# Self-attention: weight split and tables moved inside the attention block, the first x loaded first

## The edit

The two setup blocks are gone; their work is done inside the attention block. SyncE loads x of batch 0 first, then the small inputs of the tables, the four slices of Wqkv, x of batch 1 and the four slices of Wo. The steps `sw n` (split slice n) and `se part` (tables) stand in `FIRST`, which every engine follows for its own share: Wqkv is split between the steps of x of batch 0, the tables are made after the split and ahead of the rotations, statistics and normalisation of batch 1 stand ahead of projections 4 and 5, and Wo is split last. ScalarE makes the decay of the first four heads, VectorE that of the other twelve after the fourth rotation, GpSimd masks them in the same order. The raw weights lie in the buffer of the probabilities, the tables' temporaries in q/k, rotation and turned-probability buffers. New waits, all on batch 0 alone, guard what the end of a block guarded. The arithmetic left out below is that of `attention_tables`, unchanged; the function itself is removed.

```diff
--- before.py
+++ after.py
@@ -128,96 +128,6 @@
                 dve.tensor_tensor(lo, raw[:, n % RING, 0:src.shape[-1]], bits(hi), ALU.subtract).then_inc(low_done, 1)
 
 
-def attention_tables(nc, theta_base, log_xi, pi_gate, e_gate, ident, cos, sin, decay, kpad):
...
 def self_attention(nc, ident, x, wqkv_t, wo_t, theta_base, log_xi, pi_gate, e_gate, x1, NB=BATCH):
 
     SCALE = 1.0 / math.sqrt(ADH)
@@ -241,10 +151,6 @@
         decay = sb("decay", [TQ, AH, SW])
 
         kpad = [pair(f"kpad{i}", [P, GH, SEQ]) for i in range(2)]
-
-        split_weights(nc, "a_w", [(wqkv_t[:, k, :], wqkv[0][:, k, :], wqkv[1][:, k, :]) for k in range(KD)]
-                      + [(wo_t[:, k, :], wo[0][:, k, :], wo[1][:, k, :]) for k in range(KD)])
-        attention_tables(nc, theta_base, log_xi, pi_gate, e_gate, ident, cos, sin, decay, kpad)
 
         xn = sb("xn", [TQ, NQ, D])
         stats = sb("stats", [TQ, NQ, 6])
@@ -258,7 +164,8 @@
         qk = [sb(f"qk{i}", [TQ, 2, NQ, D]) for i in range(2)]
         v = [sb(f"v{i}", [TQ, NQ, D]) for i in range(2)]
         qt_ = [pair(f"qt{i}", [P, SEQ]) for i in range(2)]
-        prob = [sb(f"prob{i}", [TQ, GH, SW]) for i in range(AG)]
+        prob_all = sb("prob", [P, AG, GH, SW])
+        prob = [prob_all[0:TQ, g, :, :] for g in range(AG)]
         neg_max = sb("neg_max", [TQ, NQ, GH])
         total = sb("total", [TQ, NQ, GH])
         inv_total = sb("inv_total", [TQ, NQ, GH])
@@ -266,6 +173,18 @@
         late = sb("late", [TQ, GH, TQ])
         attnt = [pair(f"attnt{i}", [P, AG, SEQ]) for i in range(2)]
         xres = sb("xres", [TQ, NQ, D])
+
+        base = sb("base", [TQ, NQ, ADH // 2])
+        gates, ex, inv = [sb(name, [TQ, 3, AH]) for name in ("gates", "ex", "inv")]
+        rate = sb("rate", [TQ, AH])
+
+        prob_flat = prob_all[:, :, :, :].rearrange("p g h c -> p (g h c)")
+        w_raw = [prob_flat[:, i * NW:(i + 1) * NW] for i in (0, 1, 2, 0)]
+        w_raw += [prob_flat[:, NW + i * D:NW + (i + 1) * D] for i in range(3)] + [prob_flat[:, 3 * NW:3 * NW + D]]
+        theta, turns, *wrapped = [qk[1][:, i // 2, i % 2, :] for i in range(4)]
+        whole = rot_a[:, 0, :].bitcast(I32)
+        gap_i = early[:, :, :].rearrange("p h k -> p (h k)")[:, 0:SW].bitcast(I32)
+        gap = late[:, :, :].rearrange("p h k -> p (h k)")[:, 0:SW]
 
         score_bank = [ctx.enter_context(nc.psum_tensor(f"a_score{i}", [P, 512], F32)) for i in range(3)]
         turn_bank = [ctx.enter_context(nc.psum_tensor(f"a_turn{i}", [P, 512], F32)) for i in range(2)]
@@ -283,10 +202,14 @@
         pv_done, pv_high, pv_low = sem("pv_done"), sem("pv_high"), sem("pv_low")
         wo_done, wo_read = sem("wo_done"), sem("wo_read")
         own_dve, own_act = sem("own_dve"), sem("own_act")
...
+        w_in = [sem(f"w_in{i}") for i in range(2 * KD)]
+        w_high, w_low = sem("w_high"), sem("w_low")
+        gates_in, gates_exp, wrap_done, table_done = sem("gates_in"), sem("gates_exp"), sem("wrap_done"), sem("table_done")
+        ident_done, gap_done, pad_done = sem("ident_done"), sem("gap_done"), sem("pad_done")
+        rate_done, decay_done, decay_rest, masked = sem("rate_done"), sem("decay_done"), sem("decay_rest"), sem("masked")
+
+        jobs = ([(wqkv_t[:, k, :], wqkv[0][:, k, :], wqkv[1][:, k, :]) for k in range(KD)]
+                + [(wo_t[:, k, :], wo[0][:, k, :], wo[1][:, k, :]) for k in range(KD)])
 
         ORDER = "S m r p0 t0 t1 p1 t2 e p2 p3 w0 p4 p5".split()
         DVE_ORDER = "S m r p0 p6 p1 p2 p3 w0 p4 p5".split()
@@ -340,7 +263,11 @@
                     do[kind](b, g)
 
         EARLY = [("va", 0), ("no", 0), ("xt", 0), ("xt", 1)]
-        FIRST = [(0, *p) for p in EARLY + [("pr", n) for n in range(6)] + [("qk", 0)]] + [(1, *p) for p in EARLY]
+        FIRST = ([(0, *p) for p in [("se", 0), ("va", 0), ("no", 0), ("sw", 0), ("sw", 1), ("xt", 0), ("xt", 1), ("sw", 2), ("sw", 3),
+                                    ("se", 1)]
+                  + [("pr", n) for n in range(4)] + [("se", 2)]] + [(1, *p) for p in EARLY[:2]]
+                 + [(0, "pr", 4), (0, "pr", 5), (0, "qk", 0)] + [(1, *p) for p in EARLY[2:]]
+                 + [(0, "sw", n) for n in range(KD, 2 * KD)])
 
         def first(do):
 
@@ -384,9 +311,20 @@
                 sp.wait_ge(wo_read, at(b, 2, 2))
                 sp.dma_start(x1_v[b], xres[:, :, :]).then_inc(x1_out, 16)
 
+            def load_w(n):
+                wait(sp, w_low, {3: 1, 4: 2, 5: 2, 6: 2}.get(n, 0))
+                sp.dma_start(w_raw[n], jobs[n][0]).then_inc(w_in[n], 16)
+
             def front0():
-                for f in range(2):
-                    load_x(f)
+                load_x(0)
+                sp.dma_start(base[:, :, :], theta_base).then_inc(gates_in, 16)
+                for i, g in enumerate((log_xi, pi_gate, e_gate)):
+                    sp.dma_start(gates[:, i, :], g.rearrange("(o h) -> o h", o=1).broadcast_to([TQ, AH])).then_inc(gates_in, 16)
+                for n in range(KD):
+                    load_w(n)
+                load_x(1)
+                for n in range(KD, len(jobs)):
+                    load_w(n)
 
             steps(sp, front0, slot, lambda: store(NB - 1), lambda: None)
             sp.wait_ge(x1_out, 16 * NB)
@@ -414,6 +352,8 @@
 
             def turn_x(f, q, par):
 
+                if isinstance(f, int) and f == 0:
+                    pe.wait_ge(ident_done, 2)
                 pe.wait_ge(norm_done, f + 1)
                 bank = take_bank(("xt", q), xt_low, at(f, 2, q + 1))
                 for k in range(KD):
@@ -423,6 +363,8 @@
             def project(f, n, par):
 
                 q, part = n % 2, n // 2
+                if isinstance(f, int) and f == 0:
+                    pe.wait_ge(w_low, KD)
                 pe.wait_ge(xt_low, at(f, 2, 2))
                 bank = take_bank(("pr", n), *((rot_read, at(f, 4, n + 1)) if n < 4 else (v_done, at(f, 2, n - 3))))
                 for k in range(KD):
@@ -440,6 +382,8 @@
                 m.then_inc(qkt_done, 1)
 
             def output(b, q, par):
+                if isinstance(b, int) and b == 0:
+                    pe.wait_ge(w_low, len(jobs))
                 pe.wait_ge(pv_low, at(b, 4, 4))
                 bank = take_bank(("wo", q), wo_read, at(b, 2, q + 1))
                 for k in range(AG):
@@ -527,6 +471,8 @@
 
             def high_qk(b, g, par):
                 i, bank = g % 2, bank_of("qk", g)
+                if isinstance(b, int) and b == 0 and g < 2:
+                    act.wait_ge(pad_done, 4)
                 act.wait_ge(qkt_done, at(b, 4, g + 1))
                 wait(act, score_done, at(b, 12, 3 * (g - 1)))
                 act.activation(qt_[i][0][:, :], bank[:, 0:SEQ], ACT.Copy)
@@ -564,7 +510,24 @@
                 act.wait_ge(pv_done, at(b, 4, g + 1))
                 act.activation(attnt[par][0][:, g, :], bank_of("w", g, n)[:, 0:SEQ], ACT.Copy).then_inc(pv_high, 1)
 
-            do = {"e": exponents, "t": turned_prob, "w": high_attn, "pr": copy_v, "no": root_guess, "xt": high_x, "qk": high_qk}
+            def high_w(_, n, par):
+                act.wait_ge(w_in[n], 16)
+                act.activation(jobs[n][1], w_raw[n], ACT.Copy).then_inc(w_high, 1)
+
+            def tables(_, part, par):
+                if part == 0:
+                    act.wait_ge(gates_in, 64)
+                    act.activation(ex[:, :, :], gates[:, :, :], ACT.Exp, scale=-1.0).then_inc(gates_exp, 1)
+                elif part == 1:
+                    for i, out in enumerate((sin, cos)):
+                        act.wait_ge(wrap_done, i + 1)
+                        act.activation(out[:, :, :, :], wrapped[i].rearrange("p (q h f) -> p q h f", q=NQ, h=AH), ACT.Sin).then_inc(table_done, 1)
+                    act.preload_act_table_set("natural_log_exp_and_others")
+                    act.wait_ge(rate_done, 1)
+                    for h in range(GH):
+                        act.activation(decay[:, h, :], gap, ACT.Copy, scale=rate[:, h:h + 1]).then_inc(decay_done, 1)
+
+            do = {"se": tables, "sw": high_w, "e": exponents, "t": turned_prob, "w": high_attn, "pr": copy_v, "no": root_guess, "xt": high_x, "qk": high_qk}
 
             def slot(b, g, par, ahead, back):
                 walk(ACT_ORDER, b, g, par, ahead, back, do)
@@ -609,6 +572,8 @@
             def rotate(f, n, par):
 
                 q, i = n % 2, n % 2
+                if isinstance(f, int) and f == 0:
+                    dve.wait_ge(table_done, 2)
                 dve.wait_ge(proj_done, at(f, 6, n + 1))
                 wait(dve, rot_done, at(f, 4, n - 1))
                 src = bank_of("pr", n)[0:TQ, 0:D].rearrange("p (g e) -> p g e", e=2)
@@ -642,6 +607,9 @@
 
             def maxima(b, g):
                 pr = prob[g]
+                if isinstance(b, int) and b == 0:
+                    dve.wait_ge(masked, GH * (g + 1))
+                    dve.wait_ge(w_low, len(jobs))
                 wait(dve, turn_done, at(b - 1, 12, 3 * g + 3))
```

(71 more changed lines are left out.)

## What the kernel has to compute

```python
qkv = (layernorm(x) @ Wqkv.T).reshape(b, n, 3, H, dh)          # q, k, v
theta = pos[:, None] * pi_inv_freq[None, :] * sigmoid(pi_gate_logit)[:, None, None]
q_rot, k_rot = _rotate(q, cos(theta), sin(theta)), _rotate(k, cos(theta), sin(theta))
scores = einsum('bhqd,bhkd->bhqk', q_rot, k_rot) / sqrt(dh)
scores = scores - abs(i - j) / exp(log_xi)[:, None, None] * sigmoid(e_gate_logit)[:, None, None]
attn = softmax(where(causal, scores, -inf))
x = x + einsum('bhqk,bhkd->bhqd', attn, v) @ Wo.T
```

## Where the time went without the edit

| | |
|---|---|
| time, median of 3 runs | 3692.1 us (3688.8 to 3697.0) |
| profiled execution: time, span of the trace | 3688.69 us, 3687.0 us |
| mean granted TensorE clock | 0.952 |
| busy: TensorE, VectorE, ScalarE, GpSimd | 85%, 68%, 53%, 35% |

### One profiled run, no edit

How to read it: one execution, slowest core, us unless ns; L and a number is a source line. 1 busy time by engine, 2 the same in 40 slices (tenths; PEclk the granted TensorE clock), 3 DMA queues, 4 the chain that set the end, 5 groups by cost and what they waited for, 6 DMA issues and landing times. The chain is left out here.

```text
span 3687.0 us, 58045 instructions
## 1 busy us (share of the span) xinstructions
PE 3151.8 (85%) x17440; PEld 2307.7 (63%) x17440; DVE 2490.0 (68%) x4321; ACT 1946.6 (53%) x4465; POOL 1301.3 (35%) x1166
## 2 busy tenths in 40 slices
PE   2999999869589999999999999999946999980699
PEld 1777777657456666666666666666524888770487
DVE  4888888747456766666667666666756666777753
ACT  2777677735344555444545554445533335767763
POOL 2333333314345555555555555555521110000000
PEclk9999999989789999999999999999977999995799
DMA  1111111023311111111111111111034455879774
GB/s 56 31 31 30 42 34 30 27 94 125 114 46 46 42 34 41 34 47 39 44 45 32 45 41 34 47 39 44 18 131 157 143 174 194 275 267 374 267 259 150
DMA packets 289062, 342.91 MB, mean 93 GB/s; under 512 B 137761, under 2 KB 162337, under 8 KB 287777
## 3 DMA queue, kind: packets, MB, share of 16 engines
q1 hardware_dynamic: 284608, 320.40, 27.7%
q0 software_dynamic: 4320, 20.97, 1.5%
HBM read 228.04 MB, written 113.25 MB: 93 GB/s over the span
## 5 line engine op out<-in xcount | busy, mean ns | idle before, releaser
L1534 POOL TENSOR_TENSOR b_summed<-b_summed,b_expo 125x448 f32<-125x448 f32 x512 | 606.0, 1184 | 389.6 <-ACT b_expo L1360 366.6
L1448 DVE TENSOR_REDUCE b_neg_max<-b_max 112x1 fp32r<-112x750 f32 x512 | 480.1, 938 | 384.1 <-PE b_max L1251 382.1
L1360 ACT ACTIVATE b_expo<-b_score 125x448 f32<-125x448 f32 x768 | 405.2, 542 | 524.7 <-PE b_score L1271 513.7
L1251 PE MATMUL b_max<-b_k_split,b_q_twice 128*112 128x512 f32 (+1 forms) x1024 | 299.4, 374 | 78.2 <-DVE b_neg_max L1448 77.8
L1285 PE MATMUL b_pv<-b_expo,b_v 125*64 125x224 f32 x3072 | 348.0, 362 | 0.0
L1271 PE MATMUL b_score<-b_q_twice,b_k_split 128*125 128x448 f32 x768 | 296.6, 386 | 28.7 <-ACT b_expo L1360 28.6
L702 POOL TENSOR_TENSOR a_prob<-a_prob,a_inv_total 112x448 f32<-112x448 f32 (+1 forms) x128 | 164.7, 1307 | 346.6 <-DVE a_inv_total L661 346.6
L1251 PEld LDWEIGHTS b_max<-b_k_split,b_q_twice 128*112 128x112 f32 x1024 | 146.5, 176 | 222.3 <-DVE b_neg_max L1448 152.5
L1271 PE MATMUL b_score<-b_q_max,b_k_max 128*125 128x448 f32 x768 | 281.5, 367 | 0.0
L1285 PEld LDWEIGHTS b_pv<-b_expo,b_v 125*64 125x64 f32 x3072 | 198.2, 136 | 114.7 <-issue 48.2
L67 PE MATMUL d_prod<-f_wd_high,f_d_ot_high 128*128 128x512 f32 x336 | 133.1, 396 | 137.8 <-DVE f_d_ot_low L2359 137.8
(11 more groups left out here) (303 smaller groups left out, 8641.3 us busy)
## 6 DMA issues: line engine op xcount, KB each, us to landing
b_q<-qn SPq DMA_DIRECT2D x512, 56.0 KB, 2.0
b_craw<-in_ctx_t_dram SPq DMA_DIRECT2D x96, 250.0 KB, 2.8
gate<-f_g_out SPq DMA_DIRECT2D x84, 256.0 KB, 2.0
f_g_in<-gate SPq DMA_DIRECT2D x42, 512.0 KB, 4.1
up<-f_g_out SPq DMA_DIRECT2D x84, 256.0 KB, 2.3
f_o_u<-up SPq DMA_DIRECT2D x42, 512.0 KB, 9.1
f_d_p<-gated SPq DMA_DIRECT2D x72, 256.0 KB, 4.3
f_d_u<-up SPq DMA_DIRECT2D x72, 256.0 KB, 4.5
```

Of the source, the lines that this page charges most:

```text
L1251: m = pe.matmul(max_bank[0:TQ, c0:c1], q_twice[:, h, q * TQ:(q + 1) * TQ], k_split[:, j, c0:c1], start=True, stop=True)
L1360: act.activation(expo[place(u, t)][:, :], score_bank[t % 2][0:CW, 0:2 * SEQ], ACT.Exp).then_inc(exp_done, 1)
L1448: dve.tensor_reduce(neg_max[:, s:s + 1], max_bank[0:TQ, 0:CTX], AX.X, ALU.max, negate=True).then_inc(max_done, 1)
L1534: pool.tensor_tensor(summed[u % 2][:, :], first_[:, :], second[:, :], ALU.add).then_inc(summed_done, 1)
```

## A guess before measuring

It took a serial chain through three blocks ahead of the first slot, not any engine, as the bound: 32.5 + 1 - 1.5 + 4 - 2 = 34 us, so 3692.1 - 34 = 3658 us, between 3646 and 3669 us.

## Measured

The kernel now needs 0.87% less time.

| | before | after | ratio, 95% interval |
|---|---|---|---|
| time, median of 4 runs | 3692.35 us (3688.8 to 3697.0) | 3661.29 us (3659.77 to 3661.94) | 0.9913 (0.9901 to 0.9925) |
| profiled execution: span | 3687.0 us | 3658.1 us | |
| mean granted TensorE clock | 0.952 | 0.950 | |

A forecast was written before the change was run, and what follows sets the result against it.

The forecast's parts named there:

- the strongest rival: Ahead of the first slot: the gain is the fixed cost of two block boundaries, each worth half of 34 us; no chance given.
- Projections no longer behind the tables: Start to first rotation: Wqkv split at about 18.5 us, then the 13.0 us table chain; rotation at 31.5 us, 32.5 us earlier.
- The next rotations: After the first rotation: about 1 us gained as two projections wait, 1 to 2 us lost to TensorE, idle meanwhile.
- From rotation to slot: First rotation to first slot: earlier batch 1 normalisation gains about 4 us; decay rows and Wo split give 2 us back.
- The shift reaches the end: Slots and later stages: they keep their instructions, so the whole 34 us reaches the end, giving 3658 us.
- The other side: Attention slots: moved buffers or changed phase lengthen each of 64 by 0.7 us, 45 us in all, 3703 us; slower 0.02.

## Review

### Why the prediction was right

**The main cause.** The kernel got faster because work was taken off one serial chain ahead of the first slot (the attention of one group of four heads), where no engine was near its limit: in the old kernel's first 58 us VectorE was busy 30.62 us and TensorE 1.65 us. The first rotation came 33.70 us earlier, the row maxima of the first slot 34.80 us, the store of the first batch 34.91 us, and from there to the 14th store both kernels took the same time within 0.23 us.

What left the chain can be read from the old trace. From left: start, duration, engine, line, operation; VectorE's last split, GpSimd's last mask, and the first work on x:

```profile
18.20 0.69 DVE L128 TENSOR_TENSOR a_wo_low<-a_w_raw,a_wo_high 128x512 fp32r<-128x512 f32 x1 [1.21 <-ACT a_wo_high L122]
...
47.36 0.37 POOL L179 TENSOR_SCALAR_AFFINE_SELECT a_decay<-a_decay 112x224 f32<-112x224 f32 x1
...
52.42 1.29 DVE L589 BATCH_NORM_STATS2 a_stats<-a_xn 112x6 f32<-112x512 f32 x2 [9.60 <-DMA a_xn<-in_x_dram]
```

Between the end of the Wqkv split at 14.55 us and the first rotation at 64.15 us stood the Wo split (4.3 us, to 18.89 us), a boundary (0.9 us, to 19.77 us), the load of the gates and their exponential (4.6 us, to 24.40 us), the sine and cosine (13.0 us, to 37.43 us), the rest of the decay rows and their masks (10.3 us, to 47.73 us), a boundary (0.9 us, to 48.65 us), the load of x (3.8 us, to 52.42 us), its normalisation and transposition (7.0 us, to 59.39 us) and the first projection (4.8 us). In the changed kernel only the sine and cosine stand there (10.2 us); the Wqkv split itself, with the normalisation of x between its steps, ends 5.8 us later than before, at 20.33 us. The two boundaries themselves, from the last work of one block to the first instruction of the next, are 1.8 us of it, so a fixed cost of a boundary, the strongest rival, is a small part. What a boundary cost besides is that the loads behind it could not start earlier (within the 4.6 and the 3.8 us).

Putting single parts back agrees. With 3661.29 and 3659.25 us for the whole change in its two measurements, the kernel took 3681.62 us with the tables as a block of their own again, 3668.36 us with the weight split alone put back, and 3667.26 us with x of the first batch behind three weight slices. At the store of the first batch, which the loop behind it does not touch, they were 18.9, 11.2 and 8.9 us late. (The loop then took 3.3 us more with the tables apart and 2.1 us less with the split apart, so the times alone, about 21 and 8 us, show the two further from each other than they are.) These shares overlap and don't add up.

**Projections no longer behind the tables.** Forecast: Wqkv split at about 18.5 us, first rotation at 31.5 us, 32.5 us earlier. Measured: the split ended at 20.33 us and the rotation came at 30.45 us, 33.70 us earlier. Two errors of opposite sign left 1 us, and that is partly luck. The split was 1.8 us later: the load of the fourth slice waits until the first is split, which the forecast had named but sized too small; ScalarE could start on that slice only at 17.05 us. The table chain took 10.17 us (20.24 to 30.41 us), not the 13.0 us that it took before. About 0.5 us of this is the sine, which now starts as soon as its operand is ready, where ScalarE used to wait for the operands of both. Most of the rest, 2.2 us, is one operation. In the old trace it lasted 2.59 us beside GpSimd's clearing of the padded keys, and 0.43 us when it was done again for the cosine:

```profile
29.30 2.59 DVE L211 TENSOR_SCALAR t_wrapped<-t_wrapped 112x512 f32<-112x512 f32 x1
...
30.77 0.83 POOL L173 MEMSET a_kpad_low<- 128x896 f32 x1
...
35.37 0.43 DVE L211 TENSOR_SCALAR t_wrapped<-t_wrapped 112x512 f32<-112x512 f32 x1
```

The long one ends at 31.89 us, 0.29 us after the last clearing. In the changed kernel the clearing is over at 13.1 us, before the chain begins, and the same operation took 0.43 us both times:

```profile
24.96 0.43 DVE L662 TENSOR_SCALAR a_qk<-a_qk 112x512 f32<-112x512 f32 x1
```

With the tables as a block of their own again, the clearing stood beside it once more and it took 3.28 us. The Trainium skill, "SBUF — State Buffer", section "Who interferes with whom", has VectorE's tensor_scalar, in a mode that uses two ports, and a GpSimd operation exclude each other for a whole instruction. This case's traces agree in time, with 2.59 and 3.28 us beside the clearing and 0.43 us without; which mode the operation ran in they don't show.

**The next rotations.** Forecast: 1 us gained as two projections wait, 1.5 us lost to TensorE, idle meanwhile. Measured: the second rotation followed the first after 1.26 us instead of 2.77 us, and the third stood 7.33 us behind the first in both kernels, so the 1.5 us gained there were lost again by the third. The loss is the one that was forecast: TensorE had been idle for 4.38 us, and its products from 33.2 to 36.3 us took about 0.63 us each at a granted clock of 0.50 (the lower level, 1.2 GHz), where those of the old kernel, after 1.54 us of idle time, took 0.39 us.

**From rotation to slot.** Forecast: 4 us gained by normalising batch 1 earlier, 2 us given back by the decay rows and the Wo split. Measured, from the first rotation to the row maxima: 30.91 us before and 29.81 us after, so 1.1 us gained instead of 2. (To the first bias addition, a mark that leaves out a wait of the old kernel behind it, it is 0.26 us.) With the decay rows ahead of the rotation that way took 27.06 us, and without the Wo split in the front 28.67 us. Worked out from these, the decay rows cost 2.8 us and the Wo split 1.1 us, 3.9 us together, and the earlier normalisation is worth about 5 us (1.1 + 3.9), if the two costs add up, which was not tried. So both terms of the forecast were too small, by about 1 and 2 us, and the whole front came out 0.8 us better than the 34 us forecast because the rotation's extra 1.2 us and the 0.5 us not lost between the rotations outweighed this.

**The shift reaches the end.** Forecast: whole, 34 us, 3658 us. Measured: 34.68 us at the 14th store, then 1.3 us lost where the block ends, a term that the forecast lacked. By the kernel's code SyncE clears the block's semaphores one after the other, and the change adds 21 to them: 7.33 us instead of 6.04 us from the last store to the next block's first load, and 7.33 or 7.34 us in all five traces with 21 more. With 11 more it took 6.78 us and with 10 more 6.70 us, 0.06 to 0.07 us each. That leaves 33.4 us.

The medians differ by 31.06 us in the first measurement (interval of the ratio: 27.7 to 36.6 us) and by 34.5 us in the second (3659.25 us against 3693.74 us before), on either side of it. A single execution scatters by more than the 1.3 us. The changed kernel's profiled one lost a further 3 us in its last two batches; that belongs to the execution, for the same kernel once more took 54.87 us there instead of 58.96 us, at a granted clock of 0.88 instead of 0.80. And from the next block's first load to the end the same instructions took 2926.0 us in the old kernel's trace, 2927.6 and 2930.1 us in the two of the changed kernel, and up to 2931.7 us in the others. So which part of the 31.06 us is noise can't be read from one profile, and the 2.3 us between 33.4 and 31.06 us have no cause of their own shown.

**The other side.** That the moved buffers or a changed phase lengthen each of the 64 slots was the way to a slower kernel. It did not happen: from the first store to the 14th, 52 of the slots, the attention took 531.53 us before and 531.76 us after, and 531.70 us in the changed kernel's second trace.

### What to carry to other kernels

Setup that no engine is bound by is a chain: find the last thing that the first real work waits for, and move all else behind it or beside it; the gain is what leaves the chain (here tables, loads and normalisation), not the number of blocks that are merged. The order of loads counts too. Behind the first use look at what stands in each engine's list ahead of the next use: twelve rows that nobody needs yet held a statistic, a root, a copy and a bank in turn. Semaphores added to this block were paid at its end (0.06 to 0.07 us each), and a clearing by GpSimd stretched a VectorE operation of the chain beside it from 0.43 to 2.59 us. A gain of a few us is better read at a mark in the traces, such as a store, than from two medians: the stages behind it scattered by more.

### What the runs showed of the hardware that was not expected

One kernel's tail differed by 4.1 us between two executions that agreed within 0.13 us for 664 us: the same products took 45.04 us at a granted clock of 0.80 and 40.97 us at 0.88. TensorE has gaps there (busy 41 of 55 us in the second); where it is busy throughout (523 of the 532 us from 132 to 664 us) the clock was 1.00 in both.

The loop of the attention turns after every second batch. A batch that holds no turn took 40.7 to 40.8 us in all kernels; one that holds a turn took 41.04 to 43.03 us. In the changed kernel ScalarE's row at a turn shows idle time that no other engine ended, in the kernel with the early decay rows it waits for TensorE only. First the changed kernel, then the other:

```profile
343.66 0.36 ACT L478 ACTIVATE a_qt_high<-a_shared 128x224 fp32r<-128x224 f32 x1 [3.52 <-issue]
```

```profile
342.65 0.36 ACT L478 ACTIVATE a_qt_high<-a_shared 128x224 fp32r<-128x224 f32 x1 [2.04 <-PE a_shared L380]
```

That is where this kernel won 2.9 us (528.85 us instead of 531.76 us from the first store to the 14th), more than the 1.8 us that it was late at the first store. The Trainium skill, "Runtime: NRT & Kernel Launch", section "Instruction fetch mechanics", says that a taken branch to code outside the current window stalls the engine until its page is fetched. The rows agree with such a stall: ScalarE's idle time at a turn was 3.5 us here and at most 4.97 us, with the tables as a block of their own. That the place of the code in the pages decides it was not tried and is not shown.
